# A fused attention and 4-bit FFN layer: the first chunk's q tiles moved behind its FFN, dense v, and q padded with zeros in DRAM

### What does this kernel compute?

```python
def attn(x, Wq, bq, Wk, bk, Wv, bv):           # EMB 4096, 32 heads, 8 kv heads, D 128
    q = einsum('bse,edh->bsdh', x, Wq) + bq
    k = einsum('bse,edh->bsdh', x, Wk) + bk
    v = einsum('bse,edh->bsdh', x, Wv) + bv
    k = repeat(k, 4, axis=-1); v = repeat(v, 4, axis=-1)
    scores = einsum('bsdh,bseh->bsde', q, k) / sqrt(D)     # 128 x 128 for each token
    out = einsum('bsde,bseh->bsdh', softmax(scores, -1), v)
    return out.reshape(x.shape[:-1] + (EMB,))

def ffn(x, qweight, scales, zeros, lora_A, lora_B):
    W = dequantize(qweight) * scales[:, None] + zeros[:, None]   # 4096 x 4096, 4 bits
    return einsum('bsi,oi->bso', x, W) + 2.0 * (x @ lora_A.T) @ lora_B.T

xn = layernorm(x)
out = x + attn(xn, ...) + ffn(xn, ...)         # x: 1 x 16384 x 4096, float32
```

### What does the change do?

TILES puts all eight F tiles of the first chunk ahead of its Q tiles, and in the second chunk Q and one F tile ahead of V. The first chunk's windows start in the second chunk's first K tile, and the second chunk's after its V tiles. Loading and summing Wq is spread over slots 32 to 189. v is stored dense in `vch` by kv head in place of groups of nine columns per token, and the matmul of the values reads it with a stride. q goes to `qz` in DRAM, where each head's 128 values stand in a row of 1024 with zeros in the rest; 16 DMAs write zeros over the whole of it first, and a window's block diagonal is then one load of 64 partitions x 2 x 1024 values, in place of eight small ones. The lora product uses the tiles' PSUM banks and runs after K. The bias row is loaded ahead of x.

```diff
@@ -40,13 +40,13 @@
-FPRE = 2
+
 TILES = ([(0, "K", 0), (0, "K", 1), (0, "V", 0), (0, "V", 1)]
-         + [(0, "F", f) for f in range(FPRE)]
+         + [(0, "F", f) for f in range(8)]
          + [(0, "Q", 0), (0, "Q", 1)]
-         + [(0, "F", f) for f in range(FPRE, 8)]
-         + [(1, "K", 0), (1, "K", 1), (1, "V", 0), (1, "V", 1), (1, "Q", 0), (1, "Q", 1)]
-         + [(1, "F", f) for f in range(8)])
+         + [(1, "K", 0), (1, "K", 1), (1, "Q", 0), (1, "Q", 1), (1, "F", 0),
+            (1, "V", 0), (1, "V", 1)]
+         + [(1, "F", f) for f in range(1, 8)])
 NT = len(TILES)
...
@@ -57,7 +57,7 @@
 NF = len(F_ORD)
-SA = [AT[(c, "Q", 1)] * 16 + 8 for c in range(2)]
+SA = [AT[(1, "K", 0)] * 16 + 8, AT[(1, "V", 1)] * 16 + 13]
 NW = CHT // 16
...
@@ -66,6 +66,8 @@
          for h in range(2)]
 NRING = 3
+QZ = 8 * 1024 + 128
+NZERO = 16
 def unit_done_slot(u):
...
@@ -166,13 +168,17 @@
 NWQ = 64
-WQ0 = 12
+WQ_SLOT = [32 + (5 * n) // 2 for n in range(NWQ)]
 NWST = 3
 NWSUM = 4
+WQ_SUM = {s: n for n, s in enumerate(WQ_SLOT)}
+WQ_STORE = {s + 1: n for n, s in enumerate(WQ_SLOT)}
+WQ_LOAD = {(WQ_SLOT[n - NWST] + 1 if n >= NWST else WQ_SLOT[0] - 6 + n): n for n in range(NWQ)}
+
 XLOAD = {}
-_b = AT[(0, "F", 7)] * 16
+_b = AT[(0, "Q", 1)] * 16
 for _l, _s in zip(range(4, 16), (0, 0, 3, 5, _b - 8, _b + 2, _b - 1, _b + 6, _b + 7, _b + 10,
...
@@ -223,7 +229,9 @@
     ident_in = dram("identin", [128, 128], BF16, "ExternalInput")
     out_h = dram("out", [TOKC, 4096], F32, "ExternalOutput")
-    qd = dram("qd", [TOKC, 1024], BF16, "Internal")
+
+
+    qz = dram("qz", [TOKC * QZ], BF16, "Internal")
     kd = dram("kd", [TOKC, 1024], BF16, "Internal")
...
@@ -339,6 +348,8 @@
         d_stg = [sem("d_stg%d" % i) for i in range(NSTG)]
         d_win = [sem("d_win%d" % i) for i in range(4)]
+        zset = sem("zset")
+        d_zero = sem("d_zero")
         d_row = [sem("d_row%d" % i) for i in range(2)]
...
@@ -390,8 +401,6 @@
                     pe.wait_ge(oge, n_x["ogt"])
             def transposes(l, g):
-                if l >= 8 and l % 8 == 0 and g == 0:
-                    pe.wait_ge(rmaxd, 4 * NW)
                 if g == 0:
...
@@ -412,11 +421,11 @@
                 c, w, W = at
                 if q == 0:
-                    pe.wait_ge(d_win[W % 4], 160 * (W // 4 + 1))
-                    if w == 0:
-                        pe.wait_ge(att0, c + 1)
-                        pe.wait_ge(xte_d, 16 * (c + 1))
-                        pe.wait_ge(xte_a, 16 * (c + 1))
+                    pe.wait_ge(d_win[W % 4], 48 * (W // 4 + 1))
+                    if W == 0:
+                        pe.wait_ge(att0, 1)
+                        pe.wait_ge(xte_d, 32)
+                        pe.wait_ge(xte_a, 32)
                 Q = 4 * W + q
...
@@ -441,8 +450,6 @@
                 if Q >= 2:
                     pe.wait_ge(expd, Q - 1)
-                if w == 0 and q == 0:
-                    pe.wait_ge(l1ready, 2 * (c + 1))
                 b, r = W % 4, q // 2
...
@@ -475,7 +482,7 @@
                     tok = 16 * w + t
                     ins = pe.matmul(x_bank[:, t * 9:(t + 1) * 9], et[:, e0:e0 + 128],
-                                    vch[:, tok * 9:tok * 9 + 9],
+                                    vch[:, tok:tok + 8 * CHT + 1:CHT],
                                     start=True, stop=True, skip_group_check=True)
...
@@ -502,6 +509,8 @@
                 if part == 0 and half == 0 and u >= 3:
                     pe.wait_ge(gfree, u - 2)
+                if part == 0 and half == 0 and p == 0 and tt - 1 == AT[(c, "K", 1)]:
+                    pe.wait_ge(l1ready, 2 * c + 1 + r % 2)
                 if part == 0 and kind == "K" and idx == 0 and r == 0:
...
@@ -531,6 +540,8 @@
                 if part == 0 and r == 0:
                     pe.wait_ge(gfree, u - 1)
+                if part == 0 and r == 0 and p == 0 and tt - 1 == AT[(c, "K", 1)]:
+                    pe.wait_ge(l1ready, 2 * c + 2)
                 if p == 0 and r % 2 == 0 and part == 0:
...
@@ -553,12 +564,12 @@
             def lora_down(c):
                 pe.wait_ge(d_aaug, 16)
-                if c:
-                    pe.wait_ge(expd, 4 * NW * c)
+                nxt = 8 * (AT[(c, "K", 1)] + 1)
                 for b in range(2):
                     ins = None
+                    pe.wait_ge(gfree, nxt - 2 + b)
                     for k in range(32):
-                        ins = pe.matmul(b_bank[b][0:17, :], abf[:, k * 17:(k + 1) * 17],
+                        ins = pe.matmul(g_bank[(nxt + b) % 3][0:17, :], abf[:, k * 17:(k + 1) * 17],
                                         xcol(k, b * 512, 512), start=(k == 0), stop=(k == 31))
...
@@ -601,7 +611,7 @@
                 og_transposes(s)
                 lora_up(s)
-                if s < NS and i == 15 and TILES[tt][1:] == ("V", 1):
+                if s < NS and i == 15 and TILES[tt][1:] == ("K", 1):
                     lora_down(TILES[tt][0])
...
@@ -683,11 +693,10 @@
                         g, b = 4 * idx + m // 2, m % 2
                         if c and idx == 0 and m == 0:
-                            v.wait_ge(avdone, NW * c)
+                            v.wait_ge(avdone, NW)
                         if u == AT[(0, "V", 0)] * 8:
                             v.wait_ge(init_p, 1)
-                        dst = vch[:, b * 512 * 9:(b + 1) * 512 * 9].rearrange(
-                            "p (t n) -> p t n", n=9)[:, :, g]
+                        dst = vch[:, g * CHT + b * 512:g * CHT + b * 512 + 512]
                         v.tensor_scalar(dst, bank, bv[:, g:g + 1], None,
...
@@ -719,13 +728,14 @@
             def lora_rows(s):
                 for c in range(2):
-                    if s == AT[(c, "V", 1)] * 16 + 16:
+                    if s == AT[(c, "K", 1)] * 16 + 16:
+                        nxt = s // 2
                         for b in range(2):
                             v.wait_ge(l1done, 2 * c + b + 1)
                             if c and b == 0:
                                 v.wait_ge(p2done, 64 * c)
                             v.tensor_scalar(l1[0:17, b * 512:(b + 1) * 512],
-                                            b_bank[b][0:17, :], 2.0, None,
+                                            g_bank[(nxt + b) % 3][0:17, :], 2.0, None,
                                             ALU.mult).then_inc(l1ready, 1)
...
@@ -747,16 +757,16 @@
                 if l >= 8 and g == 0:
                     m = l % 8
-                    v.wait_ge(gdone, AT[(0, "F", 7)] * 8 + (m // 2) * 2 + 2)
+                    v.wait_ge(gdone, AT[(0, "Q", 1)] * 8 + (m // 2) * 2 + 2)
                 m = l % 8
                 dst = xnT[:, :].rearrange("p (k t) -> p k t", t=CHT)[
                     :, 8 * g:8 * g + 8, m * 128:(m + 1) * 128]
                 v.tensor_copy(dst, a16[0].rearrange("p (k t) -> p k t", t=128)).then_inc(xte_d, 1)
             def sum_heads(s):
-                n = s - WQ0
-                if not 0 <= n < NWQ:
-                    return
+                if s not in WQ_SUM:
+                    return
+                n = WQ_SUM[s]
                 o = (n % NWST) * 2048
...
@@ -790,14 +800,13 @@
                 row_max(s, 0)
                 first_pass(s)
+                lora_rows(s)
                 copy_row_max(s)
                 row_max(s, 1)
                 unpack(s)
                 normalise(s)
                 row_max(s, 2)
                 second_pass(s)
-                lora_rows(s)
-                sum_heads(s)
                 for l, g in TGROUPS.get((s, 1), ()):
...
@@ -807,6 +816,7 @@
                     if g % 2 == 0:
                         xt_rows(l, g)
+                sum_heads(s)
         def act_program(a):
...
@@ -942,33 +952,28 @@
                                     ALU.add).then_inc(padd, 1)
             def partial_heads(s):
-                n = s - WQ0
-                if not 0 <= n < NWQ:
-                    return
+                if s not in WQ_SUM:
+                    return
+                n = WQ_SUM[s]
                 o = (n % NWST) * 2048
                 p.wait_ge(d_wq[n % NWST], 16 * (n // NWST + 1))
                 p.tensor_tensor(wst[:, o + 1024:o + 1536], wst[:, o + 1024:o + 1536],
                                 wst[:, o + 1536:o + 2048], ALU.add).then_inc(wpart, 1)
-            def clear_windows(c):
-                if c == 0:
-                    p.wait_ge(wsumd, NWQ)
-                    for j in range(NWSUM):
-                        p.wait_ge(d_wqs[j], 16 * (NWQ // NWSUM))
-                else:
-                    p.wait_ge(xtp, 64)
-                p.memset(qbd[0:65, :], 0.0).then_inc(clr, 1)
+            def clear_windows():
+                p.wait_ge(xtp, 64)
+                p.memset(qbd[64:65, :], 0.0).then_inc(clr, 1)
                 kv = k2[64:65, :].rearrange("p (b o x) -> p b o x", b=4, o=2)
-                p.wait_ge(clr, 2 * c + 1)
+                p.wait_ge(clr, 1)
```

(72 more changed lines are left out.)

### Where does the old version spend its time?

How to read it: one execution, slowest core, us unless ns; L and a number is a source line. 1 busy time by engine, 2 the same in 40 slices (tenths; PEclk the granted TensorE clock), 3 DMA queues, 4 the chain that set the end, 5 groups by cost and what they waited for, 6 DMA issues and landing times.

```text
span 2557.6 us, 39506 instructions; the slowest of 8 cores (2449.5 to 2557.6 us)
## 1 busy us (share of the span) xinstructions
PE 2098.7 (82%) x12800; PEld 1026.6 (40%) x12800; DVE 1151.1 (45%) x1850; ACT 656.2 (26%) x881; POOL 464.9 (18%) x396
## 2 busy tenths in 40 slices
PE   0777478899988888778866799899988888889998
PEld 0433133344444444334323443334544444444443
DVE  2523357531465556545335401221566666653441
ACT  0620001110243434333123400000344434432230
POOL 1013233322001111112331100100001111124333
PEclk9988798999998898888988899999999999989999
DMA  8569989843223333233566644212223333336542
GB/s 169 191 151 298 253 250 312 272 142 133 84 83 98 110 104 117 89 109 121 144 214 201 166 87 79 67 70 83 70 81 116 97 107 93 115 113 185 166 149 78
DMA packets 197368, 355.95 MB, mean 139 GB/s; under 512 B 97458, under 2 KB 116274, under 8 KB 180787
## 3 DMA queue, kind: packets, MB, share of 16 engines
q1 hardware_dynamic: 191396, 319.46, 39.5%
q0 software_dynamic: 5776, 33.98, 8.0%
HBM read 319.64 MB, written 67.11 MB: 151 GB/s over the span
## 4 chain that ended last, share of the span: by engine, by line
PE 39%; SPq 23%; DMA 21%; DVE 6%; issue 6%; ACT 3%; POOL 1%; DVEq 0%; POOLq 0%; ACTq 0%
PE g L519 27%; SPq L1018 12%; DMA att<-wq 8%; DMA out<-xr 6%; SPq L1023 4%; PE g L544 3%; PE g L546 3%; DVE ogs L660 2%; DMA att<-kd 2%; SPq L1032 2%; DMA vch<-bqin 2%; PE b L448 1%; DVE vch L691 1%; PE a L428 1%; DMA deq<-xin 1%
## 5 line engine op out<-in xcount | busy, mean ns | idle before, releaser
L519 PE MATMUL g<-ring,xnT 128*128 128x512 bf16 x6144 | 1511.7, 394 | 48.2 <-DMA ring<-wk 17.3
L519 PEld LDWEIGHTS g<-ring,xnT 128*128 128x128 bf16 x6144 | 597.8, 100 | 730.2 <-issue 138.9
L839 ACT ACTIVATE ring<-deq 128x1024 bf16<-128x1024 int32 x256 | 264.0, 1052 | 1219.1 <-DVE deq L717 1129.6
L618 DVE TENSOR_REDUCE mb<-a 128x4 bf16<-128x512 f32 x512 | 341.6, 679 | 197.9 <-PE a L428 197.0
L941 POOL TENSOR_TENSOR xr<-xr,t 128x512 f32<-128x512 f32 x128 | 166.7, 1302 | 1425.6 <-DVE t L709 1419.8
L823 ACT ACTIVATE att<-b 128x512 bf16<-128x512 f32 x512 | 297.3, 594 | 437.9 <-PE b L448 437.5
L428 PE MATMUL a<-att 65*128 65x128 bf16 x2048 | 212.8, 229 | 108.7 <-DMA att<-kd 107.8
L544 PE MATMUL g<-xnT,ring 128*128 128x512 bf16 x512 | 207.0, 404 | 80.9 <-DVE vch L691 58.0
L428 PEld LDWEIGHTS a<-att 65*128 65x128 bf16 x2048 | 163.2, 103 | 263.2 <-issue 176.7
L448 PE MATMUL b<-att 65*128 65x512 bf16 x512 | 209.6, 409 | 31.5 <-ACT att L823 29.4
L546 PE MATMUL g<-xnT,ring 128*128 128x512 bf16 x512 | 205.9, 402 | 0.0
(11 more groups left out here) (52 smaller groups left out, 966.1 us busy)
## 6 DMA issues: line engine op xcount, KB each, us to landing
att<-wq SPq DMA_DIRECT2D x64, 1024.0 KB, 9.3
deq<-qt SPq DMA_DIRECT2D x128, 512.0 KB, 4.8
out<-xr SPq DMA_DIRECT2D x176, 256.0 KB, 2.5
xr<-xin SPq DMA_DIRECT2D x128, 256.0 KB, 3.4
att<-xin SPq DMA_DIRECT2D x8, 2048.0 KB, 9.9
ring<-wk POOLq DMA_DIRECT2D x16, 1024.0 KB, 19.9
deq<-xin SPq DMA_DIRECT2D x8, 2048.0 KB, 11.1
ring<-wv POOLq DMA_DIRECT2D x16, 1024.0 KB, 18.2
```

The source lines that it names most:

```text
L519: ins = pe.matmul(g_bank[u % 3][:, :], xcol(k, m * 128, 128), ring_at(h, pos), start=(half == 0 and pos == 0), stop=(half == 1 and pos == 15))
L618: v.reduce_max(mb[:, o:o + 4], a_bank[q % 2][:, :].rearrange("p (t e) -> p t e", e=128), axis=AX.X, negate=True).then_inc(rmaxd, 1)
L839: a.activation(ring_at(h, 4 * piece + 2 * low, 2), src, AF.Identity).then_inc(dqc, 1)
```

### How fast was the old version?

| | |
|---|---|
| time, median of 3 runs | 2560.13 us (2559.28 to 2561.24) |
| the profiled execution | 2559.13 us, span of its slowest core 2557.6 us |
| spans of the 8 cores | 2449.5 to 2557.6 us |
| PE, DVE, ACT, POOL busy | 82%, 45%, 26%, 18% of the span |
| mean granted TensorE clock of that core | 0.928 |
| DMA moved | 355.95 MB, mean 139 GB/s |
| chain that ended last | PE 39%, SPq 23%, DMA 21%, DVE 6%, issue 6%, ACT 3% |

### What was expected?

No single bound: TensorE needed nearly always, but SyncE's queue issues pace both attentions. Gains of 130 (attention), 25, 30, 40 and 40 us sum to 265, a little off for fuller queues: 2300 us, between 2220 and 2400.

### Faster or slower?

Faster: a run takes 3.1% less time than it did.

The changed kernel takes 2486.65 us (median of 4 runs) against 2560.68 us of the kernel before in the same session. The ratio is 0.9694, 95% interval 0.9650 to 0.9738: 3% faster, where 10% was forecast, and outside the range of the prediction. The profiled execution took 2490.95 us. The change itself brings 78 us by this measure.

What follows compares the result with a forecast made beforehand.

Steps and rivals of the forecast that it cites:

- some 260 us: Whole kernel: the summed gain of 265 us, a little taken off for fuller queues, giving 2300 us.
- The attention, forecast as 130 us less: Both attentions: one issue replaces eight, TensorE sets 6.9 to 7.1 us a window; about 130 us over 2 x 64 windows.
- 43 more late jobs: First attention: 43 more late jobs than before add a load and a store each, taking part of SyncE's slack.
- Wq spread over ten tiles: Wq's 64 MB spread from four stalled tiles over twelve, some 175 MB moving in about 570 us: 40 us gained.
- the 110 us: Wq's loading: the larger gain that the forecast declined to count, taking 40 us because the queues would be nearly full.
- the other way the forecast named: First FFN DMA-bound at 235 GB/s (180 us lost), attention held at 8 us a window: about 2590 us; chance of slower 0.03.
- The start, forecast as 25 us less: Kernel start: most of the 39.28 us wait for the bias row goes, 25 us.
- Dense v, forecast as 30 us less: Store of v: falls from 2544 ns to about 688 ns, every second one holding up the banks; 30 us.
- The second chunk's x, forecast as 40 us less: Loading the second chunk's x no longer queues behind late outputs: 40 us.
- The 0.42 us that the forecast took for an issue: Both attentions before: eight q issues of 0.42 us for each window, 43.6% of a stretch, window about 7.7 us.

### Why was the prediction wrong?

**The main cause.** Where some 260 us were forecast, 78 came. The step that failed is the attention, which was to save 130 us and saved 24 on the slowest core (2 in the first attention, 22 in the second). The forecast added up what SyncE's queue issues for a window and put the queue's waits at nothing. In the changed kernel the queue waits 107 times, 358.6 us in all, for stores of the output that it has just issued; with this wait taken away alone the kernel took 2405.77 us, 83 us less. The second cost is the 34 MB of zeros: with one sixteenth of them the kernel took 2413.78 us, 76 us less. With both taken away it took 2317.16 us, inside the range of 2220 to 2400 us that was forecast for the change itself.

That is not the forecast come true. The kernel before has the same wait, and with it taken away there too the time fell from 2561.59 to 2458.85 us. Between kernels without the wait the change brings 61 us, and 143 us with one sixteenth of the zeros, so some 120 of the 265 us that the forecast added up were not found in any run; the terms below say where. What the change did gain hangs on the wide load of q: with the eight small loads put back and no zeros, but all else of the change in place, the kernel took 2554.18 us, 0.9981 of the time before, with an interval that holds 1.

**The attention, forecast as 130 us less.** The step read the old attention as bound by eight issues of q for a window, took seven of them away, and let TensorE set the pace at 6.9 to 7.1 us. What fewer issues bring was not badly sized: with hardly any zeros in either kernel, one wide load in place of eight small ones brought 150 us. But it brought them to an attention that the rest of the change had made slower first. With the small loads put back, a window of the first attention took 9.5 to 9.7 us on the odd cores, the slower ones there (see the last section), against 8.3 in the kernel before with the same loads, and 8.0 against 7.4 to 7.5 in the second: about 110 us over 128 windows.

Part of that is the wait. The forecast charged 43 more late jobs to the first attention, "part of SyncE's slack". By the schedule those 43 are spread over the whole kernel, and the slots of the first attention hold 48 jobs of any kind, against 47 before. What changed is their spacing: with one in each slot, nearly every job loads into a buffer whose store was issued in the same slot, so the queue stands still until that store has landed, and the next window's loads stand behind it. The waits of SyncE's queue for it are, in the whole kernel before and after, and then in the first attention of each:

```profile
SPq L1047 <- DMA out<-xr: 176.6, 70, 9.2
SPq L1055 <- DMA out<-xr: 358.6, 107, 14.2
SPq L1047 <- DMA out<-xr: 53.5, 30, 2.9
SPq L1055 <- DMA out<-xr: 134.6, 46, 13.0
```

The columns are us in all, times and the longest. From 1800 to 2280 us of the kernel before, the stretch that gave the forecast its rows, this wait is only 11.3 us. The mean window of the first attention stayed at 8.3 us on the slowest core. Where nothing interfered TensorE did a window in 5.7 us, so its pace was not the limit that the forecast made it.

The Trainium skill (DMA: Bandwidth & Descriptors, "Anatomy of one DMA", written for DMAs from GpSimd) says that a DMA's fixed cost of about 2 us is mostly the receipt of its last write, and that the issuing sequencer is what waits on semaphores. SyncE's queue bears that out as far as the trace shows it: the wait stands on the queue, and a 256 KB store landed after 2.5 us in the median before and 3.3 us after; how much of that is the receipt no run here shows.

**The first attention did not become fast even without the wait.** Its median window was then 6.2 us, its mean 7.7. Without the first chunk's late jobs altogether the mean was 7.3 to 7.5 us. Of the rest a part is told by rows. VectorE's copy for the transposed output takes 4.7 us once in eight windows and holds the row maxima behind it, as it did before. The second chunk's lora product, 13.9 us of TensorE, stood ahead of the second attention and now stands in the middle of the first, 0.2 us a window. And where 2 MB of q's weights are loaded, the small loads of the next window land after them. The lora product and one such window of the changed kernel, which held up TensorE for 7.84 us, and then TensorE's waits of this kind in the first attention of the kernel without SyncE's wait:

```profile
1277.30 13.91 PE g L572 x64
...
1416.53 1.03 PE L528 MATMUL g<-ring,xnT 128*128 128x512 bf16 x4
1425.41 0.58 PE L437 MATMUL a<-att 65*128 65x128 bf16 x4 [7.84 <-DMA att<-kd]
...
PE a L437 <- DMA att<-kd: 50.0, 9, 12.2
```

What each of these is worth in the time of the kernel was not tried, and stays open.

**Wq spread over ten tiles (the forecast says twelve), with zeros, forecast as 40 us less.** Before, K1, V0, V1 and the first F tile took 349 us for 224 at the pace of undisturbed tiles (55.7 and 57.0 us), so 125 us were lost. After, K1, V0, V1 and eight F tiles took 742 us for 623, so 119 us are lost. In both, 13.9 us of this are the lora product; the rest goes with the loading of Wq and what moves beside it. The spreading gave next to nothing on balance. With one sixteenth of the zeros only 45 us are lost. The forecast had the right stretch and the right cause, but its own figures say more than it drew from them: 175 MB at 268 GB/s take 653 us, 83 more than the 570 it set beside them, so of the 110 us only 27 could come back. Measured from V0 to the eighth F tile were 180 MB in 676 us, 266 GB/s, and the F tiles took 66 us on average instead of 57. Of the other way the forecast named, with the first FFN bound at 235 GB/s and a window held at 8 us, the second half came in the first attention and the first in a milder form.

**The start, forecast as 25 us less.** The wait for the bias row went, but the first tile of x, which shares the queues with the first weights, landed only at 46.6 us. The statistics started 6.7 us earlier, and the first K tile ended 14 us earlier on the median core (160 for 174 us).

**Dense v, forecast as 30 us less.** The pass took 746 ns instead of 2544, and the matmuls of the values, which now read v with a stride, hardly changed: 0.58 us for 16 of them, for 0.55 before. In the second chunk V0 took 67 us before and 62 with most zeros and the wait removed; V1 took 68 and 67, the last with the first three windows of the attention in it. At 5 us a tile the four V tiles make some 20 us, an estimate; it was not run alone.

**The second chunk's x, forecast as 40 us less.** The forecast laid this loss to late outputs in the queues ahead of x. The late jobs did not vanish, they moved: before they slowed the first chunk's F6 (91 us, and 65 with the wait removed), after them the second chunk's V1 and F5 (86 and 86 us, and 68 and 59 with the wait removed). But the tile in which most of x is loaded is slow without them. Before, it is F7, 99 us for 57, and it stayed so with the wait removed; after, it is the first chunk's Q1, 101 us for 56, with no late job near it. So nothing was gained there. What makes that tile slow was not tried.

### What carries over to other kernels?

In a queue that issues in order, a load that takes its buffer from a store issued just before stalls all that stands behind it, for the store's full time to landing; count how many slots lie between a buffer's store and its next load, and move the load back or add a buffer. Fewer and larger DMAs are paid in bytes: write down when those bytes move and what the queues carry then, and price padding or zeros by that stretch. When one limit is taken off the chain, look at the whole span for the next one in the same queue before giving the stretch to TensorE. And a cost that both kernels have must be taken out of both before it is held against the change: here it was worth 83 us in the one and 100 us in the other.

### What did the runs show of the hardware?

An issue of the same small load of q took SyncE 298 ns in the median on each of the even cores and 423 ns on each of the odd ones. Cores 0, 1, 4 and 5 of the kernel before, and the wide load in the kernel after (core 1; 599 ns on core 0 too):

```profile
L1018 SPq DMA_DIRECT2D att<-qd x1024: 263/298/1325, 653.5 to 2169.1; - x171
L1018 SPq DMA_DIRECT2D att<-qd x1024: 264/423/1563, 645.4 to 2231.8; - x171
L1018 SPq DMA_DIRECT2D att<-qd x1024: 264/298/1491, 648.5 to 2163.6; - x171
L1018 SPq DMA_DIRECT2D att<-qd x1024: 264/423/1618, 654.9 to 2265.8; - x171
```

```profile
L1024 SPq DMA_DIRECT2D att<-qz x128: 579/599/1427, 1095.3 to 2221.6; - x128
```

The columns are the shortest, median and longest issue in ns and the first and last start. Over eight such issues the difference makes 1.0 us a window. The 0.42 us that the forecast took for an issue are thus those of the odd cores alone. Before, the odd cores ended 64 to 108 us later than the even ones (2519.5 to 2557.6 against 2449.5 to 2455.6 us); after, all lie between 2442.0 and 2489.4 us, with no such order; with the small loads put back the split is there again (2532.6 to 2563.6 against 2456.3 to 2483.7 us). So the metric, the slowest core, gained 3%, while the even cores gained nothing: core 4 went from 2449.5 to 2472.3 us. On them the wide load brought some 84 us and the zeros took 92 back (averages of the four in the profiled executions). A larger issue, of the wide load, took 599 to 600 ns in the median on all eight cores. Why the small one differs stays open.
